# Score products between V token blocks, a fourth weight buffer in the down projection, and 48 modulation tiles exchanged with 48 mean tiles

### What is the reference?

```python
mod = (silu(c) @ wmod).reshape(1, 6, 1, -1)           # sa, ca, ga, sb, cb, gb
h = layernorm(x) * (1 + ca) + sa
q, k = split(h @ Wq.T), split(h @ Wk.T)               # 32 half heads of 64, per token
v = h @ Wv.T
att = softmax(q . k * SCALE over the half heads)      # a 32 x 32 matrix of each token
diff = att[:16, :16] - lam * att[16:, 16:]
x = x + ga * (rmsnorm(diff @ v) * (1 - LAM_INIT) @ Wo.T + bo)
h = layernorm(x) * (1 + cb) + sb
# ternary weights: w -> clip(round(w / mean|w|), -1, 1), one mean for each of w_gate, w_up, w_down
i = silu(bitlinear(h, w_gate)) * bitlinear(h, w_up)
x = x + gb * bitlinear(fwht(i), w_down)               # activations quantized per token
```

### Which lines change?

Four things. The 1,024 score products are issued in groups of 24 behind V token blocks 4 to 14 of each pair of chunks (`SCORE_FIRST`, `SCORE_GROUP`), with the softmax split by half blocks and the evictions moved between pairs of means. All 64 remaining modulation tiles are read in the Q/K stage (`QK_G`), with their sums there; in exchange the output projection reads 64 mean tiles, four a step, where it read 48 modulation tiles; the V stage reads 64 instead of 80. The attention's first loads of V stand before its last spills. The down projection has four weight buffers, its stores stand one tile later and the residual loads two tiles behind them; the maximum folds in place.

```diff
     GVEC = [1, 0, 2, 3, 4, 5]
-    nm = 0
+    nm, ng = 0, 32
+    QK_G = [3] * 8 + [2] * 20 + [0] * 4
     for s in range(32):
         ring_order.append(("W", s + 2))
         for j in range(4):
-            if s >= 16 and j == 0:
-                ring_order.append(("G", 32 + s - 16))
+            if j < QK_G[s]:
+                ring_order.append(("G", ng))
+                ng += 1
...
-        for j in range(10):
+        for j in range(8):
             ring_order.append(("M", nm))
...
-        for j in range(3):
-            ring_order.append(("G", 48 + 3 * fo + j))
+        for j in range(4):
+            ring_order.append(("M", nm))
+            nm += 1
...
             if n == wstart - 1:
-                for b in range(28, 32):
+                q.wait_ge(score_done, 8)
+                for d in range(3):
+                    q.wait_ge(vs_done[d], 16 * (10 if d < 2 else 9))
+                vg_load(0)
+                vg_load(1)
+                for b in range(29, 32):
                     v_spill(b)
...
         for c in range(8):
-            w_hi(34 + 2 * c)
-            w_hi(35 + 2 * c)
-            for j in range(10):
-                if c == 0 and j < 2:
-                    qk_evict(31, j)
-                if c >= 1 and j in (0, 2, 4, 6):
-                    v_evict(4 * (c - 1) + j // 2)
-                if c >= 2 and c % 2 == 0 and j in (1, 3, 5, 7):
-                    sm_exp(4 * (c // 2 - 1) + j // 2)
+            for x in range(4):
+                if c == 0 and x == 0:
+                    qk_evict(31, 0)
+                    qk_evict(31, 1)
+                else:
+                    v_evict(4 * c - 1 + x)
+                if x == 0:
+                    w_hi(34 + 2 * c)
+                    w_hi(35 + 2 * c)
+                if c % 2 == 1 and x == 2:
+                    sm_exp(c // 2, 0)
+                if c % 2 == 0 and c >= 2 and x == 0:
+                    sm_exp(c // 2 - 1, 1)
                 mean(m)
-                m += 1
+                mean(m + 1)
+                m += 2
...
         for fo in range(16):
...
             for half in range(2):
+                mean(m)
+                mean(m + 1)
+                m += 2
...
-            if s == 31:
-                mv_sum(2, GACC[0])
+            if s in (7, 13, 21, 29):
+                n = (7, 13, 21, 29).index(s)
+                mv_sum(2 + n, GACC[n])
+
+        SCORE_FIRST, SCORE_GROUP = 4, 24
+
+        def scores(i, m):
+            hb, r = m // 128, m % 128
+            tt, par = 64 * hb + r // 2, r % 2
+            if m == 0:
+                for d in range(4):
+                    t.wait_ge(qk_ld[d], 16 * (i + 1))
+            if r == 0:
+                if 2 * i + hb >= 2:
+                    t.wait_ge(smsub_done, 4 * i + 2 * hb - 2)
+                else:
+                    t.wait_ge(mv_ready, 6)
...
+            if r == 127:
+                mm.then_inc(score_done, 1)
...
+                step = (8 * c + tb) % 16 - SCORE_FIRST
+                for m in range(max(0, step * SCORE_GROUP), min(256, (step + 1) * SCORE_GROUP)):
+                    scores(c // 2, m)
 
         for c in range(8):
             v_chunk(c)
-            if c % 2 == 0:
-                scores(c // 2)
...
-            for j in range(3):
-                i = 48 + 3 * fo + j
-                gemv(i, GACC[1 + (i - 48) // 16])
...
-    WDT = [arena(120 + 8 * i, 2048).bitcast(FP8) for i in range(3)]
+    WDT = [arena(kb, 2048).bitcast(FP8) for kb in (120, 128, 136, 160)]
...
         for i in range(64):
-            wd_load(i + 3)
-            if i % 4 == 3:
-                b = i // 4
-                qi, f4 = b // 4, b % 4
-                q.wait_ge(dnev_done, i + 1)
-                q.dma_start(out=y[...], in_=XT[b % 2] ...).then_inc(y_done[b % 2], 16)
-                xt_load(b + 2)
+            wd_load(i + 4)
+            if i % 4 == 0 and i >= 4:
+                y_store(i // 4 - 1)
+            if i % 4 == 2 and i >= 6:
+                xt_load(i // 4 + 1)
+        y_store(15)
```

More of the change, by code:

```diff
@@ L115, in build_program @@
     PSQ = [arena(192, 1024), arena(196, 1024)]
-    GACC = [arena(64, 2048), arena(96, 2048), arena(104, 2048), arena(96, 2048)]
+    GACC = [arena(64, 2048), arena(72, 2048), arena(80, 2048), arena(88, 2048)]
     def qkev(s):
@@ L325, in at_sp @@
             elif n < wstart:
-                c, j = divmod(n - vstart, 12)
+                c, j = divmod(n - vstart, 10)
                 if c == 0 and j == 1:
@@ L330, in at_sp @@
                     qk_spill(31)
-                if c == 0 and j == 10:
                     for d in range(3):
                         q.wait_ge(qks_done[d], 16 * (11 if d < 2 else 10))
-                    q.wait_ge(mvsum_done, 3)
+                    q.wait_ge(mvsum_done, 6)
                     qk_load(0)
-                if c in (2, 4, 6) and j == 6:
-                    q.wait_ge(score_done, 2 * (c // 2))
+                if c in (2, 4, 6) and j == 3:
+                    q.wait_ge(score_done, c)
                     qk_load(c // 2)
-                if c >= 1 and j in (5, 7, 9, 11):
-                    v_spill(4 * (c - 1) + (j - 5) // 2)
+                if c >= 1 and j in (2, 4, 6):
+                    v_spill(4 * (c - 1) + j // 2)
+                if j == 9:
+                    v_spill(4 * c)
             if n == wstart - 1:
-                for b in range(28, 32):
+                q.wait_ge(score_done, 8)
[4 more added lines that the diff above has]
+                for b in range(29, 32):
                     v_spill(b)
@@ L345, in at_sp @@
                     q.wait_ge(vs_done[d], 16 * (11 if d < 2 else 10))
-                q.wait_ge(score_done, 8)
-                vg_load(0)
-                vg_load(1)
                 for gr in range(2, 8):
@@ L354, in at_sp @@
                 xr_load(1)
-            if n >= wstart and kind == "G" and (i - 48) % 3 == 2:
-                fo = (i - 48) // 3
+            if n >= wstart and kind == "M" and (i - 128) % 4 == 3:
+                fo = (i - 128) // 4
                 if fo >= 2:
@@ L420, in v_evict, with sm_exp @@
             s_.activation(vev(b), pbk[b % 4], AF.Copy).then_inc(vev_done, 1)
-        def sm_exp(j):
-            s_.wait_ge(smsub_done, j + 1)
-            s_.activation(ebuf(j), ebuf(j), AF.Exp, scale=SCALE).then_inc(smexp_done, 1)
+        def sm_exp(i, hb):
+            s_.wait_ge(smsub_done, 4 * i + 2 * hb + 2)
+            for par in range(2):
+                j = 4 * i + 2 * par + hb
+                s_.activation(ebuf(j), ebuf(j), AF.Exp, scale=SCALE).then_inc(smexp_done, 1)
         s_.wait_ge(mv_ready, 1)
@@ L445, in at_act @@
                     qk_evict(s - 1, j)
-                if s < 16 or j > 0:
+                if j >= QK_G[s]:
                     mean(m)
@@ L449, in at_act @@
         for c in range(8):
-            w_hi(34 + 2 * c)
-            w_hi(35 + 2 * c)
-            for j in range(10):
-                if c == 0 and j < 2:
-                    qk_evict(31, j)
-                if c >= 1 and j in (0, 2, 4, 6):
-                    v_evict(4 * (c - 1) + j // 2)
-                if c >= 2 and c % 2 == 0 and j in (1, 3, 5, 7):
-                    sm_exp(4 * (c // 2 - 1) + j // 2)
-                mean(m)
-                m += 1
[L461 to L465, removed]
+            for x in range(4):
[11 more added lines that the diff above has]
+                    sm_exp(c // 2 - 1, 1)
+                mean(m)
+                mean(m + 1)
+                m += 2
+        v_evict(31)
+        sm_exp(3, 1)
         def a_hi(j):
@@ L480, in at_act @@
             s_.wait_ge(av_done, j + 1)
+            if j < 3:
+                s_.wait_ge(vs_done[j], 16 * (11 if j < 2 else 10))
             for x in range(4):
@@ L588, in at_pe @@
                 proj(s, half, pbk[n % 4], HHI, HLO, first=(n == 0)).then_inc(proj_done, 1)
-            if s == 31:
-                mv_sum(2, GACC[0])
+            if s in (7, 13, 21, 29):
[13 more added lines that the diff above has]
+                    t.wait_ge(mv_ready, 6)
+            t4, g = (tt % 8) // 2, 2 * (tt // 8) + tt % 2
+            bank = pbk[4 + 2 * par + hb]
+            st = Q2[64 * par:64 * par + 64, :].rearrange("p (i t) -> p i t", t=128)[:, :, tt]
+            mv = K2[64 * par:64 * par + 64, :].rearrange("p (i t) -> p i t", t=128)[:, :, tt]
+            mm = t.matmul(bank[32 * t4:32 * t4 + 32, (g % 16) * 32:(g % 16) * 32 + 32],
+                          st, mv, start=True, stop=True, tile_position=(64 * par, 32 * t4))
+            if r == 127:
+                mm.then_inc(score_done, 1)
         def v_chunk(c):
@@ L690, in at_pe @@
                 proj(w, half, pbk[n % 4], AHI, ALO).then_inc(wo_done, 1)
-            if fo in (5, 10):
-                mv_sum(3 + fo // 10, GACC[1 + fo // 10])
-        mv_sum(5, GACC[3])
         t.wait_ge(sacc_done, 16)
@@ L801, in at_dve @@
         w_lo(1)
+        ng = 32
         for s in range(32):
             w_lo(s + 2)
```

(69 more changed lines are left out.)

### What did one profiled run look like?

One profiled execution on the slowest core, in us unless ns is written; L12 is line 12 of the kernel. 1 busy time (PEld: TensorE's weight loads), 2 busy tenths in 40 slices (PEclk: granted clock), 3 DMA queues, 4 the chain that ended last, 5 costly groups with the idle time before them and its releaser, 6 DMA issues. The chain is left out here.

```text
span 3625.4 us, 47850 instructions; the slowest of 8 cores (3586.2 to 3625.4 us)
## 1 busy us (share of the span) xinstructions
PE 3087.5 (85%) x19066; PEld 1787.9 (49%) x19066; DVE 1739.9 (48%) x1713; ACT 1279.8 (35%) x1419; POOL 0.2 (0%) x4
## 2 busy tenths in 40 slices
PE   6899999998876877999803999999999970679899
PEld 3244444446765766444401444444444430568788
DVE  4711112221212137555576465766657666868641
ACT  2554544434445346211113444454454431101100
POOL 0000000000000000000000000000000000000000
PEclk9899999999888989999956999999999985789999
DMA  9698888888889864665442666976967937475654
GB/s 321 220 317 281 275 281 279 279 281 233 225 283 248 221 207 152 221 231 195 178 139 93 215 216 218 282 254 213 303 229 241 285 102 229 148 247 205 226 186 152
DMA packets 217708, 825.49 MB, mean 228 GB/s; under 512 B 14608, under 2 KB 104720, under 8 KB 139664
## 3 DMA queue, kind: packets, MB, share of 16 engines
q1 hardware_dynamic: 209040, 788.87, 67.6%
q10 hardware_dynamic: 8448, 33.56, 3.0%
HBM read 730.09 MB, written 92.27 MB: 227 GB/s over the span
## 5 line engine op out<-in xcount | busy, mean ns | idle before, releaser
L576 PE MATMUL PS<-AR 128*128 128x512 bf16 x4608 | 1010.2, 382 | 13.4 <-ACT AR L437 8.5
L1287 PE MATMUL PS<-AR 128*128 128x512 bf16 x4096 | 907.6, 380 | 18.1 <-DVE AR L1420 18.1
L576 PEld LDWEIGHTS PS<-AR 128*128 128x128 bf16 x4608 | 453.2, 98 | 569.2 <-issue 33.6
L1287 PEld LDWEIGHTS PS<-AR 128*128 128x128 bf16 x4096 | 401.4, 98 | 545.8 <-issue 94.1
L1340 PE MATMUL PS<-AR 128*128 128x256 bf16 x4096 | 463.0, 277 | 50.8 <-DMA AR<-tD 33.5
L789 DVE TENSOR_TENSOR AR<-AR 128x2048 bf16<-128x2048 f32 x64 | 149.6, 2346 | 741.1 <-ACT AR L396 741.0
L1340 PEld LDWEIGHTS PS<-AR 128*128 128x128 fp8e4 x4096 | 406.9, 99 | 106.0 <-issue 53.0
L401 ACT ACTIVATE AR<-AR 128x2048 f32<-128x2048 f32 x192 | 377.3, 1968 | 167.7 <-DMA AR<-wdP 125.2
L607 PE MATMUL PS<-AR 128*128 128x256 bf16 x3072 | 358.2, 282 | 36.1 <-ACT AR L420 32.3
L1199 ACT ACTIVATE AR<-AR,ppt 128x2048 int16<-128x2048 f32 x192 | 376.5, 1988 | 22.8 <-DMA AR<-wgP 22.8
L607 PEld LDWEIGHTS PS<-AR 128*128 128x128 bf16 x3072 | 310.0, 101 | 87.6 <-issue 42.2
(11 more groups left out here) (143 smaller groups left out, 1832.1 us busy)
## 6 DMA issues: line engine op xcount, KB each, us to landing
AR<-wgP SPq DMA_DIRECT2D x128, 1024.0 KB, 7.4
AR<-wuP SPq DMA_DIRECT2D x128, 1024.0 KB, 8.9
AR<-wdP SPq DMA_DIRECT2D x128, 1024.0 KB, 12.2
AR<-wmP SPq DMA_DIRECT2D x96, 1024.0 KB, 8.7
AR<-wP SPq DMA_DIRECT2D x64, 1024.0 KB, 9.0
AR<-tD SPq DMA_DIRECT2D x64, 1024.0 KB, 6.0
uscr<-AR SPq DMA_DIRECT2D x64, 512.0 KB, 12.7
AR<-uscr ACTq DMA_DIRECT2D x16, 2048.0 KB, 22.3
```

What stands on the lines that cost most here:

```text
L576: mm = t.matmul(bank, wt[:, ci * 128:(ci + 1) * 128], mv[:, ci * 1024 + half * 512:ci * 1024 + half * 512 + 512], start=(k == 0), stop=(k ...
L1287: mm = t.matmul(bank[:, :], w[:, ci * 128:(ci + 1) * 128], H2Q[:, ci * 1024 + h * 512:ci * 1024 + h * 512 + 512], start=(ci == 0), stop=(c ...
```

### How long did it take before?

| | |
|---|---|
| median of 3 runs | 3631.39 us (3625.34 to 3638.54) |
| the profiled execution: its time, its span | 3626.94 us, 3625.4 us |
| spans of the 8 cores | 3586.2 to 3625.4 us |
| TensorE, VectorE, ScalarE busy | 85%, 48%, 35% of the span |
| moved | 825.49 MB, 228 GB/s on average |
| matmuls of Q/K and output projection (L576) | 1010.2 us busy |
| matmuls of V (L607) | 358.2 us busy |
| matmuls of the down projection (L1340) | 463.0 us busy |

### Did it help?

The edit saved 3.2% of the run time.

The ratio of the changed kernel to the kernel before is 0.9684, 95% interval 0.9583 to 0.9786: 3631 us become about 3517 us, within the forecast range and 9 us below the forecast. In two of the three timed executions of the changed kernel the cores of one die ran at a lower granted clock (median of all three 3702.94 us); the comparison leaves those out. The profiled execution took 3531.37 us, span 3529.8 us on its slowest core.

A forecast was written before the change was run, and what follows sets the result against it. The prediction took TensorE to set the pace where the change acts: 3631 - 51 (score groups) - 29 (bank waits, late score load) - 30 (down projection) + 5 (output projection) = 3526 us, between 3485 and 3580 us.

The forecast's parts named there:

- TensorE's idle time in the V stage: V stage: TensorE stands still 61.0 us between bursts of score matmuls and 32.3 us for banks that ScalarE must empty.
- The score groups: V stage: 24 score products behind each of 11 token blocks in 16 let instructions arrive during long V matmuls, -51 us.
- I keep 10 us for the many switches and late fetches: V stage: 10 us of the 61.0 us of idle time between score bursts was expected to stay.
- The bank waits: V stage: some 370 us of transfers remain, so only part of the 32.3 us of waits for ScalarE goes.
- "nothing" for Q/K: Q/K stage: VectorE, 128 us busy in 660, has room for the new modulation tiles, so no change in time.
- +5 us for the output projection: Output projection: a step loads five tiles instead of four, needing 305 GB/s, more than Q/K's 276, +5 us.
- The down projection: Down stage: a fourth buffer and later stores take away nearly all of TensorE's 33.5 us wait for weights, -30 us.
- The rest of V: V stage beside the score groups: part of the bank waits and of the first score block's late load goes, -29 us.

### Why was the prediction right in the sum and wrong in its parts?

**The main cause was where I put it: TensorE's idle time in the V stage.** Of 116 us that the eight cores' median gained, V and scores gave 88 us (505.3 to 417.3); the forecast was 80 us. On the slowest core TensorE's waits inside V were 106.4 us before (61.0 and 3.7 for instructions, 32.3 for banks, 9.4 for K), and 14.5 us after, all for K. V's own matmuls also took less, 345.4 us instead of 358.2, at a mean granted clock of 0.98 instead of 0.86, and the small matmuls of the scores 14 us more.

**The score groups: forecast 51 us, measured 31.5 to 38 us.** The forecast was that instructions arrive while long V matmuls run. The mechanism held: with the scores alone put back into blocks the gaps returned, 57.6 us of them. The size failed at "I keep 10 us for the many switches and late fetches". 48 records cost 1.23 us between V blocks and 127 records 2.38 us in a block, which is some 14 us over all; and groups that start earlier meet a K that has not landed (14.5 us). With the scores back in blocks the V stage took 448.8 us instead of 417.3; with 12 tiles a chunk it took 472.5 us with blocks and 434.6 us with groups. Of the latter difference 6.6 us are a shorter wait ahead of the first attention product (17.5 to 10.9 us), so that both comparisons put the groups near 31 us.

**The bank waits: the step that failed.** I argued that the V stage's transfers, some 370 us, would hold ScalarE and leave part of the bank waits standing. The size of the transfers was right: a share of 0.89 of 407 us is 362 us. But with the exchange of tiles alone, 10 tiles a chunk instead of 12, TensorE still waited 36.0 us for banks; with ScalarE's order alone, and 12 tiles, it waited for none, the V stage fell from 505.3 to 472.5 us and the kernel took 0.9881 (0.978 to 0.9981) of its time before. In that run V's own matmuls took 345.7 us where they had taken 358.2, so more than the 32.3 us of bank waits went with the old order; 7.6 us came back as a longer wait ahead of the first attention product (9.9 to 17.5 us). It was program order: an eviction stood behind two weight splits that wait for the previous chunk's end, and behind means of tiles yet to come, and the loads of those tiles waited for the same splits.

The fewer tiles were worth 17 to 24 us in V on top of that order, 20 us without it, but not at the banks. With the exchange alone the waits for instructions and for K fell by some 25 us, while those for banks rose by some 6 us (medians of the eight cores). With groups and still 12 tiles a chunk the DMA engines' share was 1.00, and K's loads kept TensorE waiting 29.2 us instead of 14.5 us. So transfers were the next limit behind the order. In the kernel before they were not what held the banks: its share of 0.88 is a mean over stretches at more than 300 GB/s and stretches of some 12 us with next to nothing, in which the loads waited for a late weight split. The output projection ran at a share of 0.87 and 288 GB/s, where I had added 5 us for fear of that, without one wait.

**The modulation sums: a term that was missing.** I read the exchange as tiles that change their kind, and wrote "nothing" for Q/K and +5 us for the output projection; the stage that holds the output projection became 39 us shorter (521.8 to 483.2). TensorE adds up each modulation vector, and in the output projection it waited for VectorE to finish the products. Its timeline before (start, duration, [idle before]):

```profile
1560.92 6.80 PE L533 MATMUL PS<-ones,AR 128*128 128x1 f32 x32 [4.34 <-DVE AR L730]
...
1679.96 6.96 PE L533 MATMUL PS<-ones,AR 128*128 128x1 f32 x32 [6.79 <-DVE AR L730]
...
1801.74 6.96 PE L533 MATMUL PS<-ones,AR 128*128 128x1 f32 x32 [9.23 <-DVE AR L730]
```

These three took 41 us with their waits. In Q/K three more sums made V start 17 us later. So the exchange took some 22 to 24 us off TensorE's path, beside what it gave V; alone, with that, it brought the kernel to 0.9877 (0.9838 to 0.9916). The waits, 20.4 us, stand in the list of waits of the kernel before.

**The down projection: forecast 30 us, about 12 us in the traces, and nothing clear of noise in the times.** A fourth buffer and later stores were to take nearly all of the wait for weights away. With the down projection's part alone it fell as forecast, from 33.5 to 7.7 us (12.5 us in the whole change), but only 17 us of the stage went with it: TensorE now arrives earlier at the transpositions of VectorE's maximum and waits there, in the three turns within the stage 16.0 us instead of 6.3. That wait, [idle before], of the kernel before and then of the changed one:

```profile
3190.74 0.66 PE L1312 MATMUL PS<-CST,AR 128*128 128x128 f32 x2 [4.19 <-DVE AR L1518]
```

```profile
3105.53 0.66 PE L1333 MATMUL PS<-CST,AR 128*128 128x128 f32 x2 [11.98 <-DVE AR L1540]
```

And the stage starts 3 to 6 us later (151 to 152 us after gate and up with the change's part, 146 to 148 us without). There four loads of weights now stand beside the loads that VectorE waits for, where there were three. Transfers between the last gate matmul and the first down matmul (operation, KB each, us to landing), before and after:

```profile
AR<-uscr ACTq DMA_DIRECT2D x5, 2048.0 KB, 27.1
...
AR<-tD SPq DMA_DIRECT2D x3, 1024.0 KB, 15.9
```

```profile
AR<-uscr ACTq DMA_DIRECT2D x5, 2048.0 KB, 37.5
...
AR<-tD SPq DMA_DIRECT2D x4, 1024.0 KB, 21.9
```

That the fourth load is what delays the others fits all runs with and without it, but no run isolates it. With the down projection's part alone the kernel took 0.9992 (0.9942 to 1.0042) of its time before.

**The sum** came out by luck, because the errors cancel: 3631 to about 3517 us, where 3526 us were forecast. By the medians of the eight cores the down projection gave 13 us, with its later start, where 30 us were forecast, and the groups 13 to 20 us less than forecast: 30 to 37 us short. The rest of V gave 50 to 57 us where 29 us were forecast, and the tiles outside V some 21 us where the forecast was a loss of 5 us: 47 to 54 us more. Gate and up, which the change doesn't touch, took 5 us more. On the slowest core of the profile it took 1023 us, on the others 994 to 1018 us (994 to 998 us before); the run with ScalarE's order alone shows that spread too (994 to 1020 us), so I read no effect of the change from it.

### What carries over to other kernels?

Small matmuls in a long burst can be limited by the supply of their instructions: put them in groups between long ones, and as few times as that needs, because each group costs something. When TensorE waits for a bank, read the other engine's timeline before blaming transfers: what stands ahead of the eviction in program order may be what is late. And list every wait on the path of a stage, the short ones too: 41 us here hid in three sums, while a wait of 33.5 us, once taken away, came back in large part one step later.

### What did the runs show of the hardware?

TensorE's gaps in the score blocks come mostly 127 or 128 matmul records apart. The profile's queue of instructions in the V stage of the kernel before, from 842 to 1346 us (packets, MB, share):

```profile
q8 instruction: 40, 0.66, 0.6%
```

3072 V and 2048 score matmul records, each with a weight load, are 10,240 instructions, or about 256 for each of 40 packets. A packet's worth of score instructions passed in 2.2 to 2.5 us, and then mostly 3.7 to 6.1 us went by; one packet in about 7 us was all that came. Between V blocks, 192 instructions in 6.6 us, which by that count is a packet in 8.8 us, there was no gap.

That the gaps are waits for these packets shows in the packets' own records in the trace. On the slowest core of the kernel before, each of TensorE's 15 waits for instructions in V ended 0.8 to 1.6 us after a packet of 16,384 bytes on that queue had landed. Such a packet took 0.9 to 1.9 us, and in 14 of the 15 it started only 1.1 to 3.4 us after TensorE had stopped. With the exchange of tiles alone, where the DMA engines' share in V was 0.75 to 0.78, 9 of 16 packets started before TensorE had stopped, and the waits were 45 us instead of 62 (medians of the eight cores). That fewer other transfers let them start earlier fits this, but no run isolates it.

The Trainium skill's page "Runtime: NRT & Kernel Launch", section "Instruction fetch mechanics", states blocks of 16 KiB, 256 instructions; the 40 packets agree. It also states that fetching hides behind the rate of issue; here it did not, by 61.0 us.

A sum of single-column matmuls costs more than its own 3.6 to 4.1 us. In the changed kernel the granted clock was 1.00 (2.4 GHz) before the first such sum in Q/K, and 0.50 (1.2 GHz) in the 4.6 us of projection behind it (start and end, length, then busy us and count of TensorE's matmuls, its weight loads, VectorE, ScalarE and GpSimd, then the granted clock, the DMA share and GB/s):

```profile
300.00:339.40 39.40, 39.40 (x184) 17.91 (x183) 16.34 (x7) 8.00 (x9) 0.00 (x0) 1.00 0.86 291
343.40:348.00 4.60, 4.60 (x12) 1.62 (x13) 2.82 (x6) 2.46 (x3) 0.00 (x0) 0.50 0.99 408
```

The mean granted clock of the V stage rose from 0.86 to 0.98 with the gaps and the bank waits gone; with the bank waits alone gone it was 0.88.
